# Adjacent words for the stationary operands of the steps, gathered per channel, in a two-layer FNO and Walsh-Hadamard kernel

## The edit

Mixing writes its eight results of a unit into PSUM with a pitch of four words, so that the four rows of a unit stand side by side for each column and channel. ScalarE and VectorE copy whole contiguous halves. For every step, the first included, ScalarE gathers the two channels in two copies, each counted on its own, and TensorE waits for each. A stationary operand of fwd_w is then 128 adjacent words, where it had a pitch of two (step 0: read from the mixed image, a pitch of 64). The last transform takes 128 adjacent lines instead of every second one, so a partition of the result holds rows p and p+128 of an image where it held rows 2p and 2p+1. The loads of the residual and the stores of y follow that: their runs in DRAM are one row of 256 words, 1 KB, instead of two rows, 2 KB.

```diff
--- before.py
+++ after.py
@@ -409,8 +409,8 @@
     ahead, order = schedule()
     uses = uses_of_slots(ahead, order, batch)
     normed_c = normed_dram.rearrange("b f c r w -> b (f c) (r w)")
-    normed_r = normed_dram.rearrange("b f (s o) (p r) w -> b s f p o (r w)", p=HALF, o=2)
-    y_r = y_out.rearrange("b (s o) (p r) w -> b s p o (r w)", p=P, o=2)
+    normed_r = normed_dram.rearrange("b f (s o) p w -> b s f p o w", o=2)
+    y_r = y_out.rearrange("b (s o) (r p) w -> b s p (o r) w", p=P, o=2)
     with ExitStack() as ctx:
         def sb(name, shape, dtype=FP32):
             return ctx.enter_context(nc.sbuf_tensor(name, shape, dtype))
@@ -423,14 +423,14 @@
 
         spec_rows = sb("spec_rows", [P, 4 * PAIRS, C])
 
-        mixed = image[:, :].rearrange("p (r m o) -> p m o r", m=4, o=C)
+        mixed = image[:, :].rearrange("p (u t f o r) -> p t f o u r", u=ROW_UNITS, t=2, f=2, o=C)
         xin = k["xin"]
         kept = k["kept"]
 
 
 
         along_w = sb("along_w", [P, 2, UNIT], FP32R)
-        gathered = sb("gathered", [P, 2 * 2, P, 2])
+        gathered = sb("gathered", [P, 2, 2, 2, P])
         sign = sb("sign", [P, 2, UNIT], BF16)
         soft = sb("soft", [P, 2, 2, 2, W])
         freq = sb("freq", [P, 2, 2, 2, W])
@@ -440,7 +440,7 @@
 
         x_bufs = [xin[:, n] for n in range(X_BUFS - SHARED)] + [
             t.rearrange("p (f q) -> p f q", f=2)
-            for t in (gathered.rearrange("p m r o -> p (m r o)"), sign.rearrange("p s q -> p (s q)").bitcast(FP32),
+            for t in (gathered.rearrange("p o t f r -> p (o t f r)"), sign.rearrange("p s q -> p (s q)").bitcast(FP32),
                       soft[:, 0].rearrange("p o f w -> p (o f w)"))]
 
         parts = sb("parts", [P, 2 * ROW_UNITS, 6])
@@ -562,7 +562,7 @@
 
                             sp.wait_ge(y_stored[s % 2], 16 * (b * (STEPS // 2) + s // 2 + 1))
                         for f in range(2):
-                            sp.dma_start(layer_input(b, s)[HALF * f:HALF * f + HALF].rearrange("p (o q) -> p o q", o=2),
+                            sp.dma_start(layer_input(b, s).rearrange("p (o f w) -> p f o w", o=2, f=2)[:, f],
                                          normed_r[b, s, f]).then_inc(r_in[s % 2], 16)
                     if b + 1 < batch and s == STEPS - 1:
 
@@ -578,10 +578,10 @@
                             load_x(sp, b + 1, j)
                     if s >= 1:
 
-                        result = layer_input(b, s - 1).rearrange("p (o q) -> p o q", o=2)
+                        result = layer_input(b, s - 1).rearrange("p (n w) -> p n w", w=W)
                         begin = 0
                         if is_last(b, s - 1):
-                            begin = 1
+                            begin = 2
                             sp.wait_ge(first_result, 1)
                             sp.dma_start(y_r[b, s - 1, :, 0:begin], result[:, 0:begin]).then_inc(last_half_stored, 16)
                         sp.wait_ge(*in_sbuf(b, "inv_w", s - 1))
@@ -671,23 +671,18 @@
                             pe.wait_ge(first_half_normed, b + 1)
                         for q in range(8):
                             at = UNIT * i + P * q
-                            mm = pe.matmul(psum[:, bank + q // 4, P * (q % 4):P * (q % 4) + P],
-                                           image[:, at:at + P], k["mix"][:, :], start=True, stop=True)
+                            put = psum[:, bank + q % 2, :].rearrange("p (m r) -> p r m", r=ROWS)[:, q // 2]
+                            mm = pe.matmul(put, image[:, at:at + P], k["mix"][:, :], start=True, stop=True)
                     elif kind == "fwd_w":
 
-                        if i == 0:
-
-                            for q in range(ROW_UNITS - SLOTS, ROW_UNITS):
-                                pe.wait_ge(*in_sbuf(b, "mix", q))
-                        else:
-                            pe.wait_ge(step_gathered, b * (STEPS - 1) + i)
                         for o in range(2):
+
+                            pe.wait_ge(step_gathered, 2 * (b * STEPS + i) + o + 1)
                             for f in range(2):
                                 for t in range(2):
                                     at = W * f + P * t
-                                    rows_of = mixed[:, 2 * t + f, o, :] if i == 0 else gathered[:, 2 * t + f, :, o]
-                                    mm = pe.matmul(psum[:, bank + o, at:at + P], rows_of, k["wht_full"][:, :],
-                                                   start=True, stop=True)
+                                    mm = pe.matmul(psum[:, bank + o, at:at + P], gathered[:, o, t, f],
+                                                   k["wht_full"][:, :], start=True, stop=True)
                     elif kind == "fwd_h":
 
                         pe.wait_ge(*in_sbuf(b, "fwd_w", i))
@@ -712,7 +707,7 @@
                             for r in range(2):
                                 for s in range(2):
                                     mm = pe.matmul(psum[:, bank + o, W * r + P * s:W * r + P * s + P],
-                                                   along_h[:, s, o, r::2], k["wht_full"][:, :],
+                                                   along_h[:, s, o, P * r:P * r + P], k["wht_full"][:, :],
                                                    start=True, stop=True)
                             if o == 0 and is_last(b, i):
                                 mm.then_inc(first_inv_w, 1)
@@ -735,6 +730,13 @@
                     at = UNIT * i + size * q
                     act.activation(image[:, at:at + size], slot_cols(slot)[:, size * q:size * q + size], ACT.Gelu,
                                    bias=gelu_bias).then_inc(copied[slot] if q + 1 == pieces else first_half_gelu, 1)
+
+            def gather(b, step):
+
+                for o in range(2):
+                    got = mixed[:, :, :, 2 * step + o].rearrange("p t f u r -> p (t f) u r")
+                    put = gathered[:, o].rearrange("p t f (u r) -> p (t f) u r", r=ROWS)
+                    act.activation(put, got, ACT.Copy).then_inc(step_gathered, 1)
 
             def rows_in_place(b, i):
                 slot, _ = uses[b, "rows", i]
@@ -769,11 +771,15 @@
                         if i in SPILL_FROM:
 
                             act.wait_ge(spilled[SPILL_FROM.index(i)], 16 * b + 16)
-                        got = slot_cols(slot).rearrange("p (r t m) -> p t r m", t=2, m=P)
-                        put = image[:, UNIT * i:UNIT * i + UNIT].rearrange("p (r t m) -> p t r m", t=2, m=P)
+                        got = slot_cols(slot).rearrange("p (t q) -> p t q", t=2)
+                        put = image[:, UNIT * i:UNIT * i + UNIT].rearrange("p (t q) -> p t q", t=2)
                         act.activation(put[:, 0], got[:, 0], ACT.Copy).then_inc(half_copied, 1)
                         if i + NORM_AHEAD < ROW_UNITS:
                             normalise(i + NORM_AHEAD)
+                for q in range(ROW_UNITS - SLOTS, ROW_UNITS):
+
+                    act.wait_ge(*in_sbuf(b, "mix", q))
+                gather(b, 0)
                 for step in range(STEPS + 3):
                     if 1 <= step <= STEPS:
                         i = step - 1
@@ -792,10 +798,8 @@
                         part = soft[:, (step - 1) % 2].rearrange("p o f w -> p (o f w)")
                         act.wait_ge(*in_sbuf(b, "fwd_h", step - 1))
                         act.activation(part, part, ACT.Relu).then_inc(relu_made, 1)
-                    if step < STEPS:
-                        if step + 1 < STEPS:
-                            pairs = mixed[:, :, 2 * step + 2:2 * step + 4, :].rearrange("p m o r -> p m r o")
-                            act.activation(gathered[:, :, :, :], pairs, ACT.Copy).then_inc(step_gathered, 1)
+                    if step + 1 < STEPS:
+                        gather(b, step + 1)
                     if 2 <= step <= STEPS + 1:
                         i = step - 2
 
```

## The program it belongs to

```python
f = fwht(fwht(x, axis=-1), axis=-2)          # Walsh-Hadamard along w, then h
f = jnp.einsum('oc,bchw->bohw', Wq, f)       # 64x64 quaternion mixing of channels
f = jnp.sign(f) * jnp.maximum(jnp.abs(f) - T, 0.0)
y = ifwht(ifwht(f, axis=-1), axis=-2)
return y + x
```

## The kernel as it stood

| | |
|---|---|
| time, median of 3 runs | 910.59 us (909.34 to 910.72) |
| profiled execution: its span on the slowest of the 8 cores | 914.8 us (all cores 901.6 to 914.8) |
| TensorE matmul busy | 781.9 us, 85% |
| TensorE weight load busy (overlaps it) | 650.1 us, 71% |
| ScalarE busy | 574.4 us, 63% |
| VectorE busy | 507.9 us, 56% |
| GpSimd busy | 298.1 us, 33% |
| chain that ended last, by engine | PE 71%, DMA 18%, ACT 4%, DVE 4% |
| residual load, 256 KB each, x126, issue to landing | 3.9 us |
| result store, 512 KB each, x63, issue to landing | 2.8 us |
| mean granted TensorE clock of that core | 0.948 |

### One profiled run, no edit

The page is one execution under the profiler, slowest core; times in us unless marked ns, Lnnn a source line. Parts: engine busy times, 40 slices in busy tenths (PEclk is TensorE's granted clock), DMA queues, the critical chain, the costliest instruction groups (busy, mean ns, idle before and its releaser), DMA issues.

```text
span 914.8 us, 19510 instructions; the slowest of 8 cores (901.6 to 914.8 us)
## 1 busy us (share of the span) xinstructions
PE 781.9 (85%) x8340; PEld 650.1 (71%) x8340; DVE 507.9 (56%) x694; ACT 574.4 (63%) x691; POOL 298.1 (33%) x196
## 2 busy tenths in 40 slices
PE   2877975418969998999999999877997999999996
PEld 0335454314329988999999996227996999999995
DVE  0211311003874756777777775773773777777775
ACT  0211213203759937888888884567965888888882
POOL 0000000000000004767677772000002776767674
PEclk9999997667998999999999999997998999999999
DMA  8999989773956750465555657955670354545555
GB/s 254 322 327 320 287 239 325 233 219 89 328 165 277 328 178 3 162 184 186 182 176 174 183 171 221 331 200 229 265 287 2 117 177 153 177 152 172 160 163 160
DMA packets 60724, 189.41 MB, mean 207 GB/s; under 512 B 10848, under 2 KB 13536, under 8 KB 55520
## 3 DMA queue, kind: packets, MB, share of 16 engines
q1 hardware_dynamic: 56448, 170.32, 57.0%
q10 hardware_dynamic: 4192, 17.86, 6.4%
HBM read 119.47 MB, written 68.68 MB: 206 GB/s over the span
## 4 chain that ended last, share of the span: by engine, by line
PE 71%; DMA 18%; ACT 4%; DVE 4%; issue 3%; SPq 1%; ACTq 0%; DVEq 0%
PE psum L689 14%; PE psum L714 13%; PE psum L705 12%; PE psum L674 10%; DMA image<-x_modes 7%; PE psum L696 7%; PE psum L218 4%; DMA xin<-x_conv 4%; PE psum L625 3%; DMA mixed_modes<-rows 3%; DMA soft<-x_conv 2%; PE psum L635 2%; PE psum L249 2%; ACT image L726 2%; PE psum L610 2%
## 5 line engine op out<-in xcount | busy, mean ns | idle before, releaser
L816 POOL TENSOR_TENSOR soft<-soft,sign 128x1024 f32<-128x1024 f32 x64 | 137.3, 2146 | 601.8 <-ACT soft L794 601.8
L517 POOL TENSOR_TENSOR freq<-soft 128x512 f32<-128x512 f32 x128 | 160.5, 1274 | 5.0
L714 PE MATMUL psum<-wht_full,along_h 128*128 128x128 f32 x1024 | 131.6, 282 | 6.6 <-DVE along_h L924 6.6
L689 PEld LDWEIGHTS psum<-wht_full,gathered 128*128 128x128 f32 x992 | 128.4, 199 | 5.1 <-issue 0.2
L714 PEld LDWEIGHTS psum<-wht_full,along_h 128*128 128x128 f32 x1024 | 125.6, 196 | 8.4 <-issue 8.4
L689 PE MATMUL psum<-wht_full,gathered 128*128 128x128 f32 x992 | 128.3, 283 | 0.0
L674 PE MATMUL psum<-mix,image 128*128 128x128 f32 x1024 | 120.5, 282 | 6.4 <-ACT image L726 5.1
L705 PE MATMUL psum<-wht_full,freq 128*128 128x128 f32 x1024 | 125.0, 275 | 0.0
L674 PEld LDWEIGHTS psum<-mix,image 128*128 128x128 f32 x1024 | 119.7, 199 | 7.1 <-issue 5.2
L705 PEld LDWEIGHTS psum<-wht_full,freq 128*128 128x128 f32 x1024 | 119.4, 192 | 0.3
L891 DVE TENSOR_TENSOR soft<-psum,thr 128x1024 f32<-128x1024 f32 x64 | 78.3, 1224 | 70.3 <-ACT psum L786 70.3
(11 more groups left out here) (67 smaller groups left out, 817.7 us busy)
## 6 DMA issues: line engine op xcount, KB each, us to landing
image<-x_modes SPq DMA_DIRECT2D x16, 2048.0 KB, 22.8
resid<-normed SPq DMA_DIRECT2D x126, 256.0 KB, 3.9
y<-resid SPq DMA_DIRECT2D x63, 512.0 KB, 2.8
normed<-image SPq DMA_DIRECT2D x12, 2048.0 KB, 7.0
xin<-x_conv SPq DMA_DIRECT2D x40, 512.0 KB, 8.8
image<-mode_w ACTq DMA_DIRECT2D x8, 2048.0 KB, 32.1
gathered<-x_conv SPq DMA_DIRECT2D x8, 512.0 KB, 9.2
sign<-x_conv SPq DMA_DIRECT2D x8, 512.0 KB, 8.9
```

Source lines behind the costliest of these rows:

```text
L517: engine.tensor_tensor(freq[:, i % 2, s], part[:, :, 0], part[:, :, 1], op).then_inc(freq_made, 1)
L689: mm = pe.matmul(psum[:, bank + o, at:at + P], rows_of, k["wht_full"][:, :], start=True, stop=True)
L714: mm = pe.matmul(psum[:, bank + o, W * r + P * s:W * r + P * s + P], along_h[:, s, o, r::2], k["wht_full"][:, :], start=True, stop=True)
L816: pool.tensor_tensor(part, part, sign[:, i % 2, :], ALU.mult).then_inc(soft_made, 1)
```

## A guess before measuring

TensorE was taken to bound the 64 steps. From 910.6 us, 11.8 for the steps and 1.8 for the image heads came off and 1.5 for ScalarE went back: 898.5, about 899 us, range 895 to 905.

## Timing with the edit

The edit saved 0.94% of the run time.

The changed kernel takes 903.02 us (median of 6 runs, 898.60 to 906.24) against 911.87 us for the kernel before in the same comparison. The ratio is 0.9906, with a 95% interval of 0.9882 to 0.9930: 8.6 us faster, between 6.4 and 10.8. Executions in which the cores of one die ran slower than the rest are left out of every ratio and interval here but not out of the medians; without its two such runs the kernel before has a median of 910.65 us.

What follows compares the result with a forecast made beforehand.

Steps and rivals of the forecast that it cites:

- The main cause: In the 64 steps, adjacent words bring L689 and L714 from 1.88 to 1.79 us, 0.19 us a step.
- The size of the steps' gain: Over 62 to 64 steps, 0.19 us saved in each, about 11.8 us.
- Step 0, the first of an image: Head of each image: reads 1.7 us faster, less a gather of about 0.65 and a handover; net about 0.9 us, twice.
- The 1.5 us taken back for ScalarE: In the steps, the gather split in two halves adds 0.1 to 0.2 us to ScalarE; 1 to 2 us taken back.
- The rival of the transfers: Residual and y transfers: a 1 KB packet still costs 101 ns, a step 7.0 us, about 926 us; chance of slower 0.08.
- guess of 60 to 75 ns a packet: Transfers in the steps: at this cost per 1 KB packet the share stays under 0.8 and loads come in time.
- Mixing's PSUM pitch: In mixing, paced by ScalarE's copies and scaling and not TensorE, the PSUM pitch should cost nothing.

## Review

### Why the prediction was right, and why its sum was too high

The forecast was 899 us with a range of 895 to 905 and faster by 11.6 us. The kernel takes 903.0 us and is 8.6 us faster (6.4 to 10.8).

**The main cause holds as forecast.** The prediction said that TensorE alone fills a turn of the steps, and that the two transforms whose weights (the stationary operand) are read at a pitch of two words would fall from 1.88 to 1.79 us like the third. They do, and the turn went from 6.47 to 6.28 us. In the steady turn it is the pitch of the reads and nothing beside it: with only the two reads put back to every second word in the changed kernel, the turn was 6.47 us again and the ratio to the kernel before 0.9997 (0.9982 to 1.0013). With one transform changed at a time the turn was 6.36 or 6.37 us and each ratio 0.9953, and their product fits the 0.9906 measured for the whole change.

**The size of the steps' gain was a little high.** Counted were 62 to 64 turns of 0.19 us, 11.8 us. In image 0 the steps after the first four turns took 198.84 us and take 193.44, 5.40 less on nearly every core. In image 1 the mean over the cores fell by only 3.8 us, from 201.64 to 197.83. Cores at the full granted clock throughout took 200.96 before and 195.9 us after, 5.0 less. But time at the lower granted clock (1.2 GHz) rose from 1.7 to 4.75 us a core, and with some of it the same drain of the last turns took 26.50 us (mean granted clock 0.87) instead of 23.70 (1.00). The sum had no term for the clock. Its mean is about 3.04 x 2.8 / 6.9 = 1.2 us (the slower drain lost 2.8 us to 2 x 0.13 x 26.5 = 6.9 us at the lower clock), and since the slowest core sets the time, it can weigh more there. That the change brings on the lower clock is not shown. What speaks for it is the number of cores with more than 1 us of it in the drain of image 1: one of eight with the weights' pitch put back in the changed kernel, four and five with one transform changed alone, six with the whole change, and seven with 2 KB runs besides. But in the kernel before it was four.

**Step 0, the first of an image, saved half of what was forecast, because of the clock.** A head is the first four turns or so of an image's steps. Forecast for it was a net 0.9 us saved twice: step 0's reads faster by 1.7 us, less a gather of 0.65 and a handover. Gather and handover took 0.64 + 0.14 us as forecast. The saving did not hold up. Step 0's transform went from 3.85 us on the slowest core before to 2.02 us on the slowest core after, but from 3.81 to 2.98 us in the mean of all cores and images, 0.8 us and not 1.7. The sum priced a pair of weight load and matmul with adjacent words at the full clock, 0.112 us; at the lower granted clock such a pair took 0.213 us, and in 12 of 16 cases some or all of step 0 ran there. The wide reads of the kernel before took 0.22 us a pair at either level. So step 0 alone gained about as much as its gather and handover cost. The 1.3 us that the traces show for both images (the first four turns shorter by 0.97 and 1.28, mixing up to the first transform longer by 0.72 and 0.25) has to come mostly from the other turns of the head, which the sum counts among the steps. The prediction also gave the pitch of these reads as 64 words, where it is 256.

**The 1.5 us taken back for ScalarE was not needed.** Forecast was that two half gathers would keep ScalarE busy for 0.1 to 0.2 us more a step. Their records sum to 0.11 us more, but they overlap: the two took 1.14 us together where the whole gather took 1.12, and ScalarE's busy time stayed at 5.59 and 5.58 us a turn. TensorE never came to wait for it in the steady turn. In one turn of the timeline the operand of the last transform, which ScalarE's copy to `first_t` feeds, was ready at 456.34 us, and the transform started at 456.94. How much more ScalarE could carry was not tried.

**The rival of the transfers fell.** The way to be slower was that a 1 KB packet would take the 101 ns of a 2 KB one, for 926 us. The packets averaged 55 ns, and the share of the DMA engines stayed near 60%. The prediction's own guess of 60 to 75 ns a packet was not worked out from any row, and at 75 ns the share would have been 0.82 (1100 x 75 / 16 ns in 6.28 us) and not under the 0.8 that it gave. The changed kernel with 2 KB runs put back alone had the ratio 0.9913 and the same length of steps. The Trainium skill (Perfetto Trace Analysis, DMA Optimizations) says that DMAs under 2 KB have significant overhead per transfer. The transfers here stayed at 256 and 512 KB and only their runs went from 2 KB to 1 KB; for runs no such overhead shows, as a packet of half the bytes took about half the time.

**Mixing's PSUM pitch cost nothing, but not for the reason given.** The prediction said that ScalarE's copies and scaling pace mixing, and not TensorE, so that slower matmuls wouldn't be seen. The traces show the opposite: 448 matmuls follow one another for 50.31 us, 0.112 us apart, before and after. On another chip, where the granted clock was 0.81 in most of mixing, they stood 0.133 us apart and mixing took 8 us longer. Had the pitch slowed the matmuls, mixing would have become longer. It was luck for the forecast that it didn't: the matmul record has a median of 275 ns before and after, though it now writes every fourth word. The Trainium skill (Advanced Engine Details and Errata, PSUM Cachelines) says that any non-contiguous access pattern in PSUM significantly slows matmuls. Here 128 fp32 columns written at a pitch of four words show no slowing, where one would have been seen.

What stays open is the rest of the difference between 12.1 us forecast and 8.6 measured. The stretches that the change touches sum to 10.5 us in the two traces, which lies within the interval of 6.4 to 10.8, and the clock in the drain of the slowest core could hold a further part.

### What to carry to other kernels

Where TensorE fills the chain with small fp32 matmuls, compare lines of the same shape: one that takes 5% longer than its twin may read its stationary operand with a pitch, and the engines with slack should do the packing. Before moving work to such an engine, look at each of its waits in the turn, and count its records as they overlap: two gathers of 0.615 us took 1.14 us here. Check which engine paces a stretch by the distance from matmul to matmul before you call a change there free. A pitch of two fp32 words is a small cost, one of four or more a large one, so look for the wide pitches first; but a stretch that runs at the lower clock gains less: the first transform of an image here gained 0.8 us in the mean, where it gains 1.8 at the full clock.

### What the runs showed of the hardware

- The cost of a weight load against its pitch is a step. At the full granted clock the 128x128 fp32 LDWEIGHTS record took 192 ns with adjacent words, 196 at a pitch of two and 313 at 256 (medians), 327 at four and 336 at eight (means in the steps). From one pair of load and matmul to the next it was 0.112 us with adjacent words, 0.118 at two, 0.234 at four, 0.239 at eight and 0.220 at 256. The Trainium skill (Advanced Engine Details and Errata, SBUF Cachelines) tells of 16-byte lines in SBUF, each of which wants at least two hits for full performance; by that a stride of four fp32 words is too wide and one of two is free. The jump between two and four agrees with that; the small cost at two doesn't, and the measurement decides: two hits on a line were 5% short of free per pair.
- The lower granted clock, 1.2 GHz, slows only the loads that were fast. Pairs with adjacent words and those with a pitch of two both took 0.213 us there, so the 5% between them shows at the full clock alone. Pairs at a pitch of 256 took 0.213 to 0.220 us there and 0.220 at the full clock.
- Two chips ran the same mixing stretch at different granted clocks. In the trace of the changed kernel it took 62.85 us (mean over the cores, image 0), 4.9 us of it at 1.2 GHz and the rest at the full clock. On another chip it took 71.08 us in the changed kernel with only the pitch of the weights put back, whose mixing is the same: 4.8 us of it at 1.2 GHz and 51.9 us at a granted clock of 0.81, a level that the traces of the kernel before and of the changed kernel don't have. The chain of waits there, to be held against 50.31 us for 448:

```profile
286.41 58.65 PE psum L675 x440
```

That is 8 us an image, and part of why that chip needs 935.32 us for the kernel before, where the first needed 911.87. The steps, 198.84 us in both the kernel before and this variant, ran at the full clock on both, but for at most 1.1 us a core.
